# Left blocks first: the order of the blocks in the first of nine products with a 4096x4096 matrix

### What does this kernel compute?

```python
A_prime = a * adj + (1 - a) * I                       # product 0
x = layernorm(x + relu(((A_prime @ x) / rowsum(A_prime)) @ W.T + b))
x = layernorm(x + x @ W_self + ((adj @ x) / clip(rowsum(adj), 1)) @ W_neigh)   # product 1
u = x
for _ in range(3):                                    # products 2 to 6
    v = mlp_uv(adj @ u)
    u = mlp_vu(adj @ v)
x = layernorm(x + v)
x = layernorm(x + ((adj / rowsum(adj)) @ x) @ W_in + ((adj.T / rowsum(adj.T)) @ x) @ W_out)  # products 7, 8
```

### Which lines change?

The order of the blocks within each row of the first product: before, the diagonal block and those right of it came first and the blocks left of it last; after, the left blocks come first, then the diagonal and the rest. The blocks, their marks and their buffers' number stay; loads, splits and turns are planned anew from the new order.

```diff
 def cells_of(p):
 
     if p == 0:
-        return [(row, g, g < row) for row in range(NCH) for g in list(range(row, NG)) + list(range(row))]
+        return [(row, g, g < row) for row in range(NCH) for g in list(range(row)) + list(range(row, NG))]
     if p == NPROD - 1:
         return [(row, g, False) for row in range(NCH) for g in range(NG)]
```

### What does the profiler show before the change?

How to read it: one execution, slowest core, us unless ns; L and a number is a source line. 1 busy time by engine, 2 the same in 40 slices (tenths; PEclk the granted TensorE clock), 3 DMA queues, 4 the chain that set the end, 5 groups by cost and what they waited for, 6 DMA issues and landing times.

```text
span 1740.8 us, 19567 instructions
## 1 busy us (share of the span) xinstructions
PE 1729.7 (99%) x7800; PEld 1408.3 (81%) x7800; DVE 1172.1 (67%) x1221; ACT 993.7 (57%) x1271; POOL 0.2 (0%) x4
## 2 busy tenths in 40 slices
PE   9999999999999999999999999999999999999998
PEld 4477888888888888888888888888888888888887
DVE  6988796856555446555465547554497667899996
ACT  1476775344466457756564446554464446667775
POOL 0000000000000000000000000000000000000000
PEclk9999999999999999999999999999999999999999
DMA  9998986455655556455555646464656657999994
GB/s 377 421 385 330 374 331 245 166 187 200 219 219 194 190 195 257 159 198 215 197 185 207 222 172 264 168 215 175 227 209 219 223 210 293 371 362 353 381 384 174
DMA packets 66538, 438.40 MB, mean 252 GB/s; under 512 B 7056, under 2 KB 11280, under 8 KB 14224
## 3 DMA queue, kind: packets, MB, share of 16 engines
q1 hardware_dynamic: 62336, 434.93, 66.4%
q10 hardware_dynamic: 4112, 2.23, 0.4%
HBM read 435.03 MB, written 2.10 MB: 251 GB/s over the span
## 4 chain that ended last, share of the span: by engine, by line
PE 95%; DVE 2%; DMA 1%; ACT 1%; issue 0%; SPq 0%; DVEq 0%; ACTq 0%
PE ps_main L1212 18%; PE ps_main L1214 18%; PE ps_main L1213 18%; PE ps_part L1214 10%; PE ps_part L1212 10%; PE ps_part L1213 10%; PE ps_rows L1256 4%; PE ps_main L1246 3%; PE ps_h L1250 1%; PE ps_h L1251 1%; PE ps_h L1252 1%; DVE acc L946 1%; DMA first_t<-in_first 1%; PE ps_h L1212 0%; PE ps_h L1214 0%
## 5 line engine op out<-in xcount | busy, mean ns | idle before, releaser
L1202 DVE TENSOR_TENSOR pool<-land,pool 128x2048 fp32r<-128x2048 f32 x362 | 825.8, 2289 | 410.8 <-ACT pool L804 280.2
L804 ACT CAST pool<-land 128x2048 fp32r<-128x2048 f32 x298 | 568.0, 1912 | 345.0 <-PE ps_part L1214 195.7
L1212 PE MATMUL ps_main<-pool,x_hi 128*128 128x512 f32 x1412 | 556.0, 394 | 0.6 <-DVE pool L1202 0.5
L1214 PE MATMUL ps_main<-pool,x_lo 128*128 128x512 f32 x1412 | 549.7, 389 | 0.0
L1213 PE MATMUL ps_main<-pool,x_hi 128*128 128x512 f32 x1412 | 549.6, 389 | 0.0
L1212 PEld LDWEIGHTS ps_main<-pool,x_hi 128*128 128x128 f32 x1412 | 265.3, 188 | 55.5 <-issue 1.2
L1214 PEld LDWEIGHTS ps_main<-pool,x_lo 128*128 128x128 f32 x1412 | 265.1, 188 | 55.5
L1213 PEld LDWEIGHTS ps_main<-pool,x_hi 128*128 128x128 f32 x1412 | 265.3, 188 | 54.1 <-issue 1.0
L1212 PE MATMUL ps_part<-pool,x_hi 128*128 128x512 f32 x760 | 300.0, 395 | 0.0
L1214 PE MATMUL ps_part<-pool,x_lo 128*128 128x512 f32 x760 | 295.9, 389 | 0.0
L1213 PE MATMUL ps_part<-pool,x_hi 128*128 128x512 f32 x760 | 295.8, 389 | 0.0
(11 more groups left out here) (143 smaller groups left out, 927.6 us busy)
## 6 DMA issues: line engine op xcount, KB each, us to landing
land<-in_at SPq DMA_DIRECT2D x320, 1024.0 KB, 4.9
land<-in_a SPq DMA_DIRECT2D x64, 1024.0 KB, 5.6
land<-in_a_rows SPq DMA_DIRECT2D x24, 1024.0 KB, 8.6
x_res<-in_x SPq DMA_DIRECT2D x7, 256.0 KB, 12.1
out<-h ACTq DMA_DIRECT2D x7, 256.0 KB, 5.5
land<-in_at SPq DMA_DIRECT2D x4, 256.0 KB, 5.7
land<-in_at SPq DMA_DIRECT2D x2, 512.0 KB, 7.7
agg<-in_xt SPq DMA_DIRECT2D x4, 256.0 KB, 13.7
```

The lines of the kernel that those rows point to most:

```text
L804: nc.scalar.copy(pool[:, HI[v], :], loaded(v)).then_inc(act_groups, 1)
L1202: nc.vector.tensor_tensor(pool[:, RAW[v], :], loaded(v), pool[:, HI[v], :].bitcast(F32), ALU.subtract).then_inc(lo_done, 1)
L1212: nc.tensor.matmul(bank[:, :], tile(hi, jt), block_hi, start=t.first and j == 0, stop=False)
L1214: return nc.tensor.matmul(bank[:, :], tile(lo, jt), block_hi, start=False, stop=t.final and j == GJ - 1)
```

### How long did it take before?

| | us |
|---|---|
| measured, median of 3 | 1742.97 (1742.22 to 1743.2) |
| profiled execution, its own time | 1742.68 |
| its span | 1740.8 |
| TensorE busy | 1729.7 (99%) |
| VectorE busy | 1172.1 (67%) |
| ScalarE busy | 993.7 (57%) |
| DMA moved | 438.40 MB, mean 252 GB/s |

### Faster or slower?

The kernel now needs 0.94% more time.

The kernel after takes 1759.31 us (1758.23 to 1759.5) against 1742.87 us (1742.22 to 1743.2) for the one before, measured together: 16.4 us slower, a ratio of 1.0094 with a 95% interval of 1.0082 to 1.0106. In the profiled execution the span grew from 1740.8 to 1756.4 us, by 15.6 us.

The account below looks back on a forecast made before the run. The prediction took TensorE to bound the first product, with the DMA engines as full beside it. It summed 1743.0 - 1 (work earlier) + 1 (seam) + 0.3 to 1743.3 us, between 1739.5 and 1748.5 us.

Parts of the forecast that it names:

- no change: Whole kernel: a time within 0.2% of the kernel before, forecast at 1743.3 us; chance 0.56.
- That TensorE bounds the first product: First product: TensorE is the limit, 39.4 of 40 us busy from 20 to 60 us, 40 of 40 from 120 to 160.
- Left blocks first can only ease the stretch where the DMA is full: First product: left blocks first give TensorE more work per load earlier; about 1 us won.
- The rival that was named: First product: left blocks clog buffers while VectorE is busy, three rows lose a turn, 7 us, 1750 us; slower overall 0.27.
- The seam between the products: End of first product: second turns covering the last epilogue shrink by up to 2.5 us, left blocks wait longer; 1 us lost.

### Why was the prediction wrong?

The prediction was 1743.3 us, no change, with a range of 1739.5 to 1748.5 us. The kernel took 1759.31 us, 16.4 us more than before. Some words first. Block (1,0) is row 1, chunk 0. A split block is cast by ScalarE into a second buffer and then subtracted by VectorE; a turn is its 12 matmuls (8 recorded ones for an unsplit block). A left block has a second turn, for the second product. The seam is where the first product ends and the second begins.

The main cause: blocks left of the diagonal keep two buffers each until their second turn, and with these blocks first they keep them for longer (the first of them for 64 us after it landed), so that later loads, which go out only when a buffer is freed, are late: by 8.1 us at the 33rd block. TensorE then runs dry as rows 4 and 6 open. A third dry spell comes at the seam, for want of second turns to fill it. Taking the second turns at once gave half of the loss back, 8.2 us; for the other half the account rests on the traces, and is not shown by a run.

**That TensorE bounds the first product** was right for the kernel before (idle for 11.1 us of 1740.8), but it was taken for a reserve that it isn't. From 60 to 122 us the DMA engines have next to no slack (share 0.98), and what parts TensorE from a dry spell is only how many blocks have landed ahead of it. The prediction read the busy share, not this lead. At the 25th block the lead from landing to first matmul was 13.7 us before and 7.3 us after.

**"Left blocks first can only ease the stretch where the DMA is full"** was the step that failed. It counted work for TensorE per load (two turns instead of one) and not buffers. That left blocks hold two buffers each it did say, but only of the last row, within the 1 us that it put on the seam; for the rest of the product the term was put at nothing, and there two dry spells followed, with 6.1 us of idle and 3.2 us of clock. The 24 unsplit blocks of the first product need one buffer for one turn. A left block needs two, one for each half of the split, for as long as its second turn is not done, and the planner takes second turns only when no first turn is ready, while unsplit blocks keep first turns ready all the time. Block (1,0) landed at 34.7 instead of 52.5 us and freed its buffers at 98.7 instead of 90.5 us. With (2,0) and (2,1) six of 11 buffers were held. From 60 to 122 us the DMA share fell from 0.98 to 0.85, about 8.1 us of transfer that did not take place, and the 33rd block landed 8.1 us later (130.2 against 122.1 us).

That buffers pace the loads is shown by a run with the same plan and 18 MB less traffic in the first product: every issue between 90 and 116 us came at the same time to within 0.2 us, those at 98.7, 104.2 and 109.6 us at the ends of those second turns, and the kernel still took 1755.81 us. That the holding makes the order dear is shown by a pair of runs in which second turns of the first product are taken at once: 1751.11 us in the new order, where the dry spell at 212 us was gone, and 1748.09 us in the old, 3.0 us apart instead of 16.4. Of these 13.4 us, 8.2 were won by the new order and 5.5 lost by the old one, at the seam. One more buffer gave the new order 4.0 us back (1755.27 us) and the old one nothing (1742.46 us), but the trace of the new one shows no shorter spells at the row openings (2.7 and 3.9 us); what went was the spell at the seam. The Trainium skill says in "Perfetto Trace Analysis", section "Optimization Strategy", that consistent bubbles on the engine that should be saturated, the same gap repeating, can mean that there isn't enough SBUF for the next tile. The trace agrees as to the cause, but shows three single gaps of 1.9 to 3.2 us, the first of them 24 us after the end of the second turn that freed the last of the six buffers (109.6 and 134.1 us).

**The rival that was named** was this one: left blocks clog the buffers, TensorE loses a turn at three rows, 7 us, 1750 us. The mechanism was right for two of the three places, the openings of rows 4 and 6, down to VectorE: there the subtraction of the first block began 3.5 and 5.9 us after its cast had ended, since VectorE first had the sum of two raw blocks and, at row 6, the epilogue of row 5 to do. The third place is the seam, so the count of three is in part luck. The idle time was well sized: 2.9, 3.2 and 1.9 us, 8.0 in all. Two things were missing. The first is the clock. After each spell the granted clock fell from 2.4 to 1.2 GHz: the windows of 9, 10 and 10 us around the spells have a granted clock of 0.83 where it was 1.00 before, and the starts of matmuls lie 0.43 us apart instead of 0.23. That is 1.5 + 1.7 + 1.7 = 4.9 us on top. The Trainium skill describes the two levels, cold at 1.2 and warm at 2.4 GHz, in "TensorE: Matmul & The Clock Gate", section "What's actually happening"; the trace agrees. The second is small losses elsewhere, 3.2 us, among them one at 36 us, where row 1 now opens on a block that has to be split, so that TensorE has nothing for 1.4 us. And the case was judged less likely than no change, on the ground that nothing was removed or added.

**The seam between the products** was seen in kind and sized too small. The prediction gave 1 us for less cover of the last epilogue by second turns, one turn of 2.5 us fewer. Two second turns started after the last row's last first turn had begun, instead of five, so that three turns of 2.7 us were missing, and TensorE then waited for the new x of the last row: 1.9 us idle in place of 0, and 1.7 us for the clock, 3.6 us in all. The other runs bear this out: with three, four or five second turns left no spell stands at the seam, with two 1.9 us, with one 3.3 us, with none 3.0 us. With one left this seam costs the old order 5.1 of the 5.5 us by which 1748.09 us is slower.

**Which rows** matter the prediction did not ask. With left blocks first in rows 3, 5 and 7 alone the kernel took 1759.65 us, in rows 1 and 2 alone 1749.68 us, in rows 4 and 6 alone 1743.76 us. In rows 3, 5 and 7 the left blocks then follow straight on those of the row before: five in a row at row 3, none of which can be freed before its second turn, and no block was issued for 12.7 us. In the order before, the blocks to the right of the diagonal, which free their buffers after one turn, stood between the two groups.

Left open: how the 16.4 us divide between the groups of rows, since the three parts alone add up to 26 us; and how much of the spells at 134 and 212 us is due to rows 4 and 6 opening on a left block, whose subtraction waits for VectorE's sum of the first two blocks. With loads on time that costs 1.5 us (0 to 3.1 us by the interval). With late loads it counts for more at the opening itself: TensorE ran out at 134.1 us, the cast of (4,0) had ended at 132.2 us, and an estimate from the 2.3 us of a subtraction gives a ready block at 134.5 us had it not had to wait, in place of 138.1 us. In the order before, the first block of row 4 waited in the same way (cast from 122.1 us, subtraction from 127.1 us), but the unsplit block (4,5) filled that time. But an opening in the old order doesn't save the time. With left blocks first in rows 3, 5 and 7 alone, the 33rd block came late too (128.9 us), row 4 opened as before and almost without a spell (8.87 of 9 us busy from 132 us), and the spell came at 147 us instead, before block (4,0), and took 6.5 us. All rows but 4 and 6 in the new order were not run.

### What carries over to other kernels?

When an order is changed in which some items stay in their buffers for a second use, count buffers times the time held, not work per load: an item that comes earlier and is freed no earlier takes the place of loads. Read how far the landed blocks are ahead of their first use, since a busy share of 99% says nothing of that lead, and look for the dry spell well behind the place where buffers were short. See also what opens a row: here the two spells of late loads stood where the first block had the longest way to its first matmul. A few dry spells on TensorE cost more than their idle time; here 8.0 us of idle brought another 4.9 us of half clock.

### What was not expected of the hardware?

A spell of idle of 2 to 3 us was not always followed by a fall of the clock. In the kernel after, 2.9, 3.2 and 1.9 us of idle each were (granted clock 0.83 in the window); 2.4 us at 115 us in the run with rows 1 and 2 changed, and 2.7 us at 134 us in the run with one more buffer, were not (1.00). At the seam the same 1.9 us were followed by a fall in the kernel after and by none in the run with 18 MB less traffic (1.00 from 303 to 316 us). So in these runs the length of a spell alone doesn't tell what it costs.
